# Two attentions on strips of the matmul array, with the output bias and the expert bias moved

### What is the reference?

```python
# layer 0 attention: 16 heads of 16
q = (layernorm(x) @ Wq + bq); k = ctx @ Wk + bk; v = ctx @ Wv + bv
attn = softmax(clip(einsum('bhqd,bhkd->bhqk', q, k) * 16 ** -0.5, -1e4, 1e4))
x = x + einsum('bhqk,bhkd->bqhd', attn, v).reshape(8, 100, 256) @ Wo + bo
x = x + top1_moe(layernorm(x))                       # 8 experts, hidden 1024
# layer 1 attention: 8 heads of 64, one null key and value put beside the 361
q = l2norm(stable_layernorm(x) @ Wq) * q_scale; k = l2norm(ctx @ Wk) * k_scale
attn = softmax(where(mask, einsum('bhid,bhjd->bhij', q, k) * 8, -FLT_MAX))
x = x + stable_layernorm(einsum('bhij,bhjd->bhid', attn, v) @ Wo)
x = x + moe(layernorm(x))                            # 64 experts, 8 a token, router with e_bias, shared expert
```

### What was edited?

The first attention gets functions of its own. It takes four heads (a quad) at once: the queries lie in two copies, each with every other head zeroed, made by ScalarE when it takes them from PSUM; a score matmul contracts over one strip of 32 partitions, and its four results go to four PSUM banks. VectorE's clip clips from below and gives the row maxima in one instruction for each head; GpSimd clips from above and negates and clamps the maxima. A column of ones beside each head's V gives the sums. Weighted sums read `v_all` directly and go over the four strips in turn. The output bias is added to `x` by GpSimd ahead of time. The second attention, also written out, contracts over the 64 partitions of a head, with the query scale in ScalarE's copy. In both, the loops are unrolled over all batches with no extra batch. The router's weights and the expert bias `e_bias` get a place in the freed space and are loaded before the second attention.

```diff
-                    nc.scalar.activation(A0.qT[:, m, bass.ds(b * NQ, NQ)], q_ps[:, m, :], ACT.Identity,
-                                         bias=bq0s[:, m:m + 1], scale=SCALE0).then_inc(q_stored, 1)
+                    for r in range(2):
+                        nc.scalar.activation(q0_all[:, r, m, bass.ds(b * NQ, NQ)], q_ps[:, m, :], ACT.Identity,
+                                             bias=bq0m[:, r, m:m + 1], scale=parity[:, r:r + 1]).then_inc(q_stored, 1)
...
+    def pool_add_bias0(pool):
+        pool.wait_ge(wo0_loaded, 32)
+        for b in range(B):
+            pool.wait_ge(xn_ready, b + 1)
+            nc.gpsimd.tensor_tensor(x[:, b + 1, :], x[:, b + 1, :], bo0_rows, ALU.add).then_inc(bo0_added, 1)
...
-            for hh in range(2):
-                last = nc.tensor.matmul(score_ps[j % 2][0:NQ, hh, 0:L.nk], qm[p][:, h + hh, :],
-                                        L.kT[:, (h + hh) // L.hpc, bass.ds(b * L.nk, L.nk)], start=True, stop=True)
+    def quad0(m):
+        b, c, odd = m // QUADS0, m % QUADS0 // 2, m % 2
+        return b, c, [(strip, (strip // 2) ^ odd) for strip in range(4)]
+    def head0(c, strip, r):
+        return 8 * c + 2 * strip + r
+    def pe_attend0(pe):
+        def scores(m):
+            if m > 0:
+                pe.wait_ge(A0.clipped, 2 * m)
+            b, c, heads = quad0(m)
+            for strip, r in heads:
+                at = slice(32 * strip, 32 * strip + 32)
+                last = nc.tensor.matmul(psum[0:NQ, strip, 0:NKV], q0_all[at, r, c, b * NQ:(b + 1) * NQ],
+                                        A0.kT[at, c, b * NKV:(b + 1) * NKV], start=True, stop=True)
+            last.then_inc(A0.scores_ready, 1)
+        def transposes(n):
+            pe.wait_ge(A0.exp_done, n + 1)
+            if n > 0:
+                pe.wait_ge(A0.probsT_ready, 2 * n)
...
+        def weighted(m):
+            b, c, heads = quad0(m)
+            pe.wait_ge(A0.probsT_ready, 4 * m + 4)
...
+            for t in range(3):
+                for strip, r in heads:
+                    h = head0(c, strip, r)
+                    at = 32 * (h % 4)
+                    last = nc.tensor.matmul(o_ps[at:at + 32, h // 4, :], v_all[0:rows[t], b, t, 32 * h:32 * h + 32],
+                                            probsT0[(2 * m + strip // 2) % 4][0:rows[t], t,
+                                                                              strip % 2 * NQ:(strip % 2 + 1) * NQ],
+                                            start=(t == 0), stop=(t == 2))
...
+        for m in range(2):
+            scores(m)
+        for m in range(M0):
+            transposes(2 * m)
+            if m > 0:
+                weighted(m - 1)
+            transposes(2 * m + 1)
+            if m + 2 < M0:
+                scores(m + 2)
+            b, s = m // QUADS0, m % QUADS0
+            if b > 0 and s in finish:
+                finish[s](b - 1)
...
+    def act_attend0(act):
+        def exps(n):
+            act.wait_ge(A0.clamped, 2 * n + 2)
+            for hh in range(2):
+                row = probs[:, n % NPB, hh, 0:NKV]
+                last = nc.scalar.activation(row, row, ACT.Exp, bias=negmax[:, n % NPB, hh:hh + 1])
+            last.then_inc(A0.exp_done, 1)
...
+            take(2 * m)
+            take_tail(2 * m)
+            if b > 0 and s == 0:
+                finish_take(b - 1)
+            if m + 1 < M0:
+                exps(2 * m + 2)
+            take(2 * m + 1)
+            if m + 1 < M0:
+                exps(2 * m + 3)
...
+    def pool_attend0(pool):
+        for n in range(2 * M0):
+            pool.wait_ge(A0.clipped, n + 1)
+            nc.gpsimd.tensor_scalar(negmax[:, n % NPB, :], row_top[:, n % NPB, :], -1.0, -CLAMP, ALU.mult, ALU.max
+                                    ).then_inc(A0.clamped, 1)
+            pair = probs[:, n % NPB, :, 0:NKV]
+            nc.gpsimd.tensor_scalar(pair, pair, CLAMP, -CLAMP, ALU.min, ALU.max).then_inc(A0.clamped, 1)
+    def dve_attend0(dve):
+        def clip(n):
+            dve.wait_ge(A0.scores_ready, n // 2 + 1)
+            if n >= NPB:
+                dve.wait_ge(A0.transposed, n - NPB + 1)
+            for hh in range(2):
+                last = nc.vector.tensor_scalar(probs[:, n % NPB, hh, 0:NKV], psum[0:NQ, n % 2 * 2 + hh, 0:NKV], -CLAMP, None,
+                                               ALU.max, ALU.max, accum_out=row_top[:, n % NPB, hh:hh + 1])
+            last.then_inc(A0.clipped, 1)
+        def take_tail(n):
+            dve.wait_ge(A0.transposed, n + 1)
+            nc.vector.tensor_copy(probsT0[n % 4][0:TAIL, FULL, :], pT_ps[0:TAIL, FULL, :]).then_inc(A0.probsT_ready, 1)
...
+    def pe_attend1(pe):
+        def scores(n):
+            if n >= 2:
+                pe.wait_ge(A1.max_ready, n - 1)
+            b, s = n // PAIRS1, n % PAIRS1
+            for hh in range(2):
+                at = slice(HD1 * hh, HD1 * hh + HD1)
+                last = nc.tensor.matmul(score_ps[n % 2][0:NQ, hh, 0:NK1], A1.qT[at, s, b * NQ:(b + 1) * NQ],
+                                        A1.kT[at, s, b * NK1:(b + 1) * NK1], start=True, stop=True)
+            last.then_inc(A1.scores_ready, 1)
...
+            for t in range(3):
+                for hh in range(2):
+                    at = slice(HD1 * hh, HD1 * hh + HD1)
+                    h = 2 * s + hh
+                    last = nc.tensor.matmul(o_ps[at, s, :], v_all[0:rows1[t], b, t, HD1 * h:HD1 * h + HD1],
+                                            probsT[n % 2][0:rows1[t], t, hh * NQ:(hh + 1) * NQ],
+                                            start=(t == 0), stop=(t == 2))
...
     def sp_load_ffn1(sp):
-        for p in range(2):
-            sp.wait_ge(A1.vs_loaded[p], 32 * (B // 2))
+        sp.wait_ge(v1_stored, 3 * B)
+        sp.wait_ge(ctxT_split, B + 1)
```

More of the change, by code:

```diff
@@ L330, in build @@
     we_loaded = [sem(f"we_loaded{p}") for p in range(2)]
[L332 to L362, removed]
@@ new lines, in build, with __init__ @@
+    A0 = Attn0()
+    NK1 = NKV + 1
+    class Attn1:
+        def __init__(s):
+            s.kT = kT_all[:, 0:4 * B * NK1].rearrange("p (c n) -> p c n", c=4)
+            s.qT = qT_all[:, 0:4 * B * NQ].rearrange("p (c n) -> p c n", c=4)
+            s.scores_ready = sem("L1_scores_ready")
+            s.max_ready = sem("L1_max_ready")
+            s.exp_done = sem("L1_exp_done")
+            s.transposed = sem("L1_transposed")
+            s.probsT_ready = sem("L1_probsT_ready")
+            s.attended = sem("L1_attended")
+            s.out_taken = sem("L1_out_taken")
+            s.tok_ready = sem("L1_tok_ready")
+            s.inv_ready = sem("L1_inv_ready")
+            s.normalised = sem("L1_normalised")
+            s.tokT_in_psum = sem("L1_tokT_in_psum")
+            s.tokT_ready = sem("L1_tokT_ready")
+            s.projected = sem("L1_projected")
+            s.added = sem("L1_added")
+            s.stats_ready = sem("L1_stats_ready")
@@ L588, in pool_attend @@
[L588 to L618, removed]
-            for hh in range(2):
-                last = nc.tensor.matmul(score_ps[j % 2][0:NQ, hh, 0:L.nk], qm[p][:, h + hh, :],
-                                        L.kT[:, (h + hh) // L.hpc, bass.ds(b * L.nk, L.nk)], start=True, stop=True)
-            last.then_inc(L.scores_ready, 1)
+                    for r in range(2):
+                        nc.scalar.activation(q0_all[:, r, m, bass.ds(b * NQ, NQ)], q_ps[:, m, :], ACT.Identity,
+                                             bias=bq0m[:, r, m:m + 1], scale=parity[:, r:r + 1]).then_inc(q_stored, 1)
@@ L633, in finish_transpose_back @@
+            for c in range(2):
                 last = nc.tensor.transpose(y_ps[:, c * NQ:(c + 1) * NQ], o_tok[:, c * P:(c + 1) * P],
                                            ident[0:NQ, 0:NQ])
-            last.then_inc(L.tokT_in_psum, 1)
+            last.then_inc(A0.tokT_in_psum, 1)
         def finish_project(b):
[L638 to L661, removed]
-                                                   probs[:, j % NPB, hh, t * P:t * P + nrows[t]], ident[0:NQ, 0:NQ])
-                last.then_inc(L.transposed, 1)
-                scores(j + LOOK, 2 * i + (j + LOOK) // L.ppb, n + LOOK - 1)
-                if s < len(finish):
-                    finish[s](b)
-                pe.wait_ge(L.probsT_ready, n + 1)
-                if s == 0:
-                    pe.wait_ge(L.vs_loaded[p], 32 * i + 32)
-                    pe.wait_ge(L.out_taken, b + 1)
-                for hh in range(2):
-                    h = 2 * s + hh
-                    g, strip = (h * L.vcols) // P, (h * L.vcols) % P
-                    for t in range(3):
-                        last = nc.tensor.matmul(o_ps[strip:strip + L.vcols, g, :],
-                                                vs[p][0:nrows[t], t, h * L.vcols:(h + 1) * L.vcols],
-                                                probsT[j % 2][0:nrows[t], t, hh * NQ:(hh + 1) * NQ],
```

(235 more changed lines are left out.)

301 lines of the change are left out of this document (100 added, 201 removed).

### What did one profiled run look like?

How to read it: one execution, slowest core, us unless ns; L and a number is a source line. 1 busy time by engine, 2 the same in 40 slices (tenths; PEclk the granted TensorE clock), 3 DMA queues, 4 the chain that set the end, 5 groups by cost and what they waited for, 6 DMA issues and landing times.

```text
span 903.3 us, 16635 instructions
## 1 busy us (share of the span) xinstructions
PE 819.3 (91%) x5047; PEld 649.7 (72%) x5048; DVE 420.5 (47%) x989; ACT 435.9 (48%) x1130; POOL 230.7 (26%) x245
## 2 busy tenths in 40 slices
PE   4998999999996299997999979999589999999996
PEld 3775666666665288985667647777367999999996
DVE  1224666666665211116777735445763333334333
ACT  1334666766664133324555566666342444444442
POOL 4002111111100600001221221010032766676662
PEclk9998999999996599998999999999878999999998
DMA  5121000000505558511110021112003444344431
GB/s 126 37 61 67 35 33 33 21 12 33 207 0 186 179 175 287 196 32 38 32 29 21 0 66 61 38 66 72 0 0 102 130 132 123 111 125 124 124 117 44
DMA packets 62550, 74.00 MB, mean 82 GB/s; under 512 B 6303, under 2 KB 51490, under 8 KB 62398
## 3 DMA queue, kind: packets, MB, share of 16 engines
q1 hardware_dynamic: 59550, 70.15, 24.7%
q10 hardware_dynamic: 1952, 1.91, 0.7%
q0 software_dynamic: 1024, 1.64, 0.6%
HBM read 54.62 MB, written 7.22 MB: 68 GB/s over the span
## 4 chain that ended last, share of the span: by engine, by line
PE 77%; DVE 9%; issue 5%; DMA 3%; ACT 1%; POOL 1%; SPq 1%; DVEq 0%; POOLq 0%; ACTq 0%
PE psum L620 13%; PE psum L676 9%; PE psum L661 7%; PE psum L1758 5%; PE psum L1756 5%; PE psum L1757 5%; PE psum L1041 3%; PE psum L1054 3%; PE psum L640 3%; PE psum L1771 2%; PE psum L1772 2%; PE psum L1770 2%; DMA v_all<-in_L_ffn_W_dram 2%; PE psum L521 2%; PE psum L1310 2%
## 5 line engine op out<-in xcount | busy, mean ns | idle before, releaser
L620 PE MATMUL psum<-kT_all,qm 128*100 (+2 forms) x408 | 144.8, 480 | 6.6 <-POOL qm L594 6.6
L693 ACT ACTIVATE probs<-probs,negmax 100x361 f32<-100x361 f32 (+1 forms) x200 | 117.3, 593 | 11.2 <-DVE negmax L777 7.2
L676 PEld LDWEIGHTS psum<-probsT,vs 128*32 128x32 f32 (+3 forms) x1152 | 68.3, 118 | 36.0 <-ACT probsT L724 25.4
L723 ACT ACTIVATE probsT<-psum 128x400 f32<-128x400 f32 x96 | 48.2, 502 | 88.0 <-PE psum L661 87.2
L620 PEld LDWEIGHTS psum<-kT_all,qm 128*100 128x100 f32 x408 | 62.1, 171 | 38.8 <-POOL qm L594 6.9
L1880 DVE TENSOR_TENSOR kT_all<-kT_all 128x400 f32<-128x400 f32 x60 | 36.5, 608 | 114.5 <-ACT kT_all L1814 107.5
L676 PE MATMUL psum<-probsT,vs 128*32 128x100 f32 (+3 forms) x1152 | 88.7, 255 | 0.0
L1756 PE MATMUL psum<-xT_high,we_high 128*128 128x400 f32 x240 | 83.2, 347 | 0.0
L1758 PE MATMUL psum<-xT_high,we_low 128*128 128x400 f32 x240 | 82.8, 345 | 0.0
L1757 PE MATMUL psum<-xT_low,we_high 128*128 128x400 f32 x240 | 82.5, 344 | 0.0
L1853 POOL TENSOR_TENSOR h_low<-v_all,h_high 128x400 fp32r<-128x400 f32 x60 | 63.1, 1052 | 65.4 <-ACT h_high L1818 65.3
(11 more groups left out here) (331 smaller groups left out, 1552.1 us busy)
## 6 DMA issues: line engine op xcount, KB each, us to landing
v_all<-in_L_ffn_W_dram SPq DMA_DIRECT2D x16, 1024.0 KB, 6.5
kT_all<-coefT_dram SPq DMA_DIRECT2D x30, 400.0 KB, 3.5
vs<-v_all SPq DMA_DIRECT2D x16, 512.0 KB, 3.0
v_all<-in_L_ffn_Wg_dram SPq DMA_DIRECT2D x31, 128.0 KB, 2.2
v_all<-in_L_ffn_Wu_dram SPq DMA_DIRECT2D x31, 128.0 KB, 2.2
v_all<-in_L_ffn_Wd_dram SPq DMA_DIRECT2D x31, 128.0 KB, 2.1
ctx_nat<-in_ctx_dram SPq DMA_DIRECT2D x17, 192.0 KB, 2.4
xs_dram<-zeros SPq DMA_DIRECT2D x1, 2048.0 KB, 7.3
```

The lines of the kernel that those rows point to most:

```text
L620: last = nc.tensor.matmul(score_ps[j % 2][0:NQ, hh, 0:L.nk], qm[p][:, h + hh, :], L.kT[:, (h + hh) // L.hpc, bass.ds(b * L.nk, L.nk)], sta ...
L676: last = nc.tensor.matmul(o_ps[strip:strip + L.vcols, g, :], vs[p][0:nrows[t], t, h * L.vcols:(h + 1) * L.vcols], probsT[j % 2][0:nrows[t] ...
L693: last = nc.scalar.activation(probs[:, j % NPB, hh, 0:L.nk], probs[:, j % NPB, hh, 0:L.nk], ACT.Exp, bias=negmax[:, j % NPB, hh:hh + 1], s ...
```

### How long did it take before?

| what | value |
|---|---|
| time, median of 3 runs (lowest to highest) | 904.5 us (904.08 to 904.83) |
| the profiled execution: own time, span | 905.08 us, 903.3 us |
| TensorE matmul busy | 819.3 us, 91% |
| TensorE weight load busy | 649.7 us, 72% |
| VectorE busy | 420.5 us, 47% |
| ScalarE busy | 435.9 us, 48% |
| GpSimd busy | 230.7 us, 26% |
| mean granted TensorE clock | 0.953 |
| share of TensorE in the chain that ended last | 77% |

### What was expected?

The prediction took TensorE to bound both attentions, with ScalarE a near second limit. Savings of 52 and 6 us in the first attention and 22 and 4 us in the second sum to 84 us: 820 us, range 790 to 855.

### What happened to the run time?

Change in run time: -11.6%.

The changed kernel takes 799.28 us (median of 4 runs, 799.21 to 800.8), the kernel before 904.49 us: a ratio of 0.8841, with a 95% interval of 0.8826 to 0.8856, so 105 us less.

The account below looks back on a forecast made before the run.

Parts of the forecast that it names:

- TensorE sets the pace in both attentions: Both attentions: TensorE is the limit, busy 147.68 of 152 us in the first, where a pair of heads takes 2.73 us.
- Transposes stay as they are: Both attentions: the change leaves the transposes alone, 0.58 us of a pair's 2.73 us in the first.
- Only neighbours in the order overlap: Score and weighted-sum matmuls on strips: a factor of 1.6, not 4, so 2.15 to 1.34 us a pair.
- A pair at 1.92 us, and 52 + 6 us less in the first attention: First attention: 0.81 us less on 64 pairs, 52 us; query copies, bias matmul and V copies gone, an estimated 6 us.
- ScalarE is a near second limit: First attention: ScalarE's share of a pair before the change is 1.73 us, and it loses sums and half the tail copies.
- this side case: Full strip overlap: ScalarE and the chain VectorE, GpSimd, ScalarE limit a pair at 1.65 us, 17 us less: 800 us.
- GpSimd's clip as the new pace setter (the way to slower): First attention: strips don't overlap, the clamp takes 3 us a pair, 17 us more: 921 us; chance of slower 0.05.
- Second attention, 22 + 4 us: Second attention: pieces of 0.7 us a pair on 32 pairs, 22 us, and 4 us at its start.
- The restructuring, priced at 20 us with no overlap (885 us): Whole kernel: if matmuls on different strips do not overlap, only some 20 us of gain are left, 885 us.
- The forecast's own terms for it, 6 and 4 us: 6 us at the first attention's start and in its batch ends, 4 us at the second attention's start.

### Why was the prediction right, and which term was too small?

The main cause of the 105 us is that matmuls on different strips of the array run at the same time. With all scores contracting over 128 partitions and the sums ordered strip by strip, everything else of the change kept, the kernel took 864.1 us, against 799.3 us with the strips and 904.5 us before: about 65 us are the overlap's, about 40 us the restructuring's. Both figures are good to some 9 us. The forecast was 820 us with a range of 790 to 855; the measured 799.3 us lies near its lower end, because two terms were too small: how much the strips overlap, and what the restructuring gives without them.

**TensorE sets the pace in both attentions.** Right. In the first attention before it was busy 147.68 of 152 us, and it had 98% of the chain of waits. Lengthening only its score bursts, from 0.87 to 2.59 us, brought 38 of the 105 us back.

**Transposes stay as they are.** Right for their own length, 0.72 to 0.75 us for six, before and after. But what follows them starts a little later: in the second attention the score burst began 0.58 us after the transposes before the change and 0.67 us after it.

**Only neighbours in the order overlap, so scores and weighted sums become quicker by a factor of 1.6.** This is the step that failed for the four strips. It was argued from an fp32 matmul showing as two records on one strip, one behind the other. The eight records of four heads take 0.87 us on four row strips and 2.59 us at full height, at a clock of 0.96 and 1.00: a factor of 3.0. The weighted sums go from 1.31 to 0.72 us, a factor of 1.8, by order alone: piece by piece over the strips instead of strip by strip. On the two strips of the second attention the scores did go from 1.38 to 0.86 us, a factor of 1.6. The Trainium skill says, in "TensorE: Matmul & The Clock Gate", Measured speedup vs the span model, that four row tiles with a contraction of 32 measured 3.07x (with 512 columns, here 361); by that rule, the trace agrees with its 3.0.

**A pair at 1.92 us, and 52 + 6 us less in the first attention.** Too small: that attention and the start before it became 78.5 us shorter (203.9 to 128.3 us, and 2.9 us at the start). The forecast compared paces without the closes of batches (transpose, normalise, project), 2.73 and 1.92 us. Measured in the same way, from the scores of one quad (four heads) to those of the next where TensorE has no close in between (151.35 to 154.46 us), a quad takes 3.11 us and a pair 1.55 us. So a pair gained 1.18 us, not 0.81: 64 * 1.18 = 75 us where 52 us were forecast. With closes, a pair went from 2.99 us (four batches from 154.34 to 250.02 us) to 1.79 us (three batches from 137.04 to 179.98 us). The closes' share of a pair, 0.26 and 0.24 us, hardly fell.

**ScalarE is a near second limit; with full overlap a pair takes 1.65 us and the kernel 800 us.** Close: 1.55 us and 799.3 us (the forecast's terms, 820 less 17, give 803 us), so this side case, and not the forecast itself, had the pace. In the three batches named ScalarE was busy 39.4 of 42.9 us and TensorE 39.2 us. With GpSimd's clip from above left out, 0.79 us a pair, ScalarE's 8.3 us of waits for it went, the first attention took 121.6 us instead of 128.3 and the kernel 791.5 us; ScalarE then had 75% of the stage's chain of waits, TensorE 24%. No run made ScalarE's own work shorter, so that it is the floor is read from these shares, not shown. Part of the agreement with 800 us is luck: the case left out the clock, which cost something at the stage's start (0.53 from 72 to 90 us, where three quads took 14.5 us and later three take 10.7 us), and it had the restructuring too small.

**GpSimd's clip as the new pace setter (the way to slower).** It did not come: GpSimd takes 0.79 + 0.22 = 1.01 us a pair, not 3 us, and the strips do overlap.

**Second attention, 22 + 4 us.** The sizes were right, 23.1 us in the stage and 2.5 us ahead of it, but all 22 us had been put down to the strips. The score burst went from 1.38 to 0.86 us, the sums from 0.96 to 0.74 us. With the scores at full height and the sums head by head the stage took 115.9 us, against 101.0 us with the strips and 124.1 us before, so 15 of the 23 us are the overlap's and 8 us the restructuring's. With both heads' scores on the same 64 rows instead it took 124.2 us; held against that, all 23 us are the overlap's. Why one strip of 64 rows is slower than full height is in part the change of height told below; the rest is open.

**The restructuring, priced at 20 us with no overlap (885 us).** Too low: it is worth 40 us, as the kernel without overlap took 864 us. The forecast's own terms for it, 6 and 4 us, add up to 10 us, so it does not account for its 20 us either. Of it 27.7 us lie in the first attention (203.9 to 176.2 us) and 8.2 us in the second. A part is clear from the rows of the first attention: before, a pair's weighted sums followed right behind ScalarE's copy of the same pair, with TensorE's weight loads idle 0.53 us each time; after, a quad's sums run one quad late, and find their operands ready. The bias matmul and GpSimd's zero-padded copies of the queries are gone too. These parts were not run one by one, so how the 40 us divide among them is open.

### What carries over to other kernels?

Where heads are small, put neighbouring matmuls on different row strips (here also on different PSUM banks, which no run varied), and weighted sums on different column strips, and order the loops so that consecutive matmuls change the strip: here this was worth 65 of 904 us in fp32. Do not leave a long run of such matmuls on one strip of 32 rows: here that took 109 us more than the same matmuls at full height. Then look for the next engine at once, since here the order of the sums made 32 bursts 0.59 us shorter, 19 us, and the stage only 6.4 us. And compare like with like: a pace without the closes of batches with another without them.

### What did the runs show of the hardware that was not expected?

With small matmuls on one strip of 32 rows the granted clock was low. With all scores of the first attention on one row strip it averaged 0.56 over 114 us in which TensorE was busy 113, that is near the lower of its two levels (1.2 and 2.4 GHz) most of the time, and the kernel took 946.4 us. A TensorE without a pause can stay at the lower level: between 94 and 120 us of that run it was busy 26 of 26 us at 0.50. With the same matmuls at full height the clock was 1.00 and the kernel took 837.6 us. On four strips at once it was 0.96 and 799.3 us. The score burst took 2.67 us where that run had the high clock and 5.13 us where it had the low one, and transposes and sums lengthened with it, 0.75 to 1.28 us and 0.72 to 1.23 us.

The changed kernel itself shows this at the start of its first attention: 0.53 from 72 to 90 us, with score bursts of 1.54 us in place of 0.87. With the scores at full height, everything else the same, the clock was 1.00 there. The kernel before, at full height too, had 0.50 from 75 to 80 us, after 3 us in which TensorE did nothing, and 0.94 in the ten us behind. On one strip of 64 rows, in the second attention, the clock stayed at 0.99. What it is about the 32-row strip that goes with the low clock was not tested further.

A change between full-height and strip matmuls costs a little. From the start of six transposes to the start of the score burst behind them lie 0.58 us at full height (before, and again in the run with everything at full height) and 0.67 us on two strips of 64 rows. The 0.67 us stand as well with both heads on one strip of 64 rows, where nothing overlaps; a pair then takes 2.94 us against 2.78 us at full height.

The sums' order alone changed the burst by a factor of 1.8, 1.31 against 0.72 us, but the kernel by only 3.1 us (802.35 against 799.28 us) and the first attention by 6.4 us.
